# Two more split pairs a tile, and another order of the first tiles, in a three-layer interaction kernel

**Trace summary.** One profiled execution on the slowest core, in us unless ns is written; L12 is line 12 of the kernel. 1 busy time (PEld: TensorE's weight loads), 2 busy tenths in 40 slices (PEclk: granted clock), 3 DMA queues, 4 the chain that ended last, 5 costly groups with the idle time before them and its releaser, 6 DMA issues.

```text
span 1307.9 us, 12596 instructions
## 1 busy us (share of the span) xinstructions
PE 1238.1 (95%) x4188; PEld 771.6 (59%) x4188; DVE 1117.2 (85%) x964; ACT 675.0 (52%) x774; POOL 996.0 (76%) x612
## 2 busy tenths in 40 slices
PE   0569999999999999999999999999999999999998
PEld 0336666666666666666665666666665666666656
DVE  1559999999995999999995999999997799999881
ACT  1225556655545655555555555556654456655542
POOL 6848888888885888888885888888886688855552
PEclk9879999999999999999999999999999999999998
DMA  6976777676675676666775566777775477674300
GB/s 207 313 258 229 262 276 255 251 249 243 223 242 199 230 256 233 240 226 237 244 276 218 179 235 229 249 276 256 257 258 191 148 276 263 243 263 169 131 30 1
DMA packets 82306, 295.03 MB, mean 226 GB/s; under 512 B 11567, under 2 KB 21551, under 8 KB 56512
## 3 DMA queue, kind: packets, MB, share of 16 engines
q1 hardware_dynamic: 72000, 291.58, 61.8%
q0 software_dynamic: 10240, 2.64, 2.5%
HBM read 291.55 MB, written 52.24 MB: 263 GB/s over the span
## 4 chain that ended last, share of the span: by engine, by line
PE 91%; DMA 4%; SPq 1%; ACT 1%; issue 1%; POOL 1%; DVE 0%; ACTq 0%; DVEq 0%
PE z_ps L368 21%; PE z_ps L376 18%; PE z_ps L390 18%; PE z_ps L377 16%; PE z_ps L347 14%; DMA x0t<-gathered 2%; PE spare_ps L422 1%; PE spare_ps L413 1%; PE spare_ps L411 1%; DMA right_sb<-x0t 1%; POOL gathered L306 1%; PE spare_ps L412 1%; ACT high L585 1%; DMA x0c<-x0t 1%; DMA x0t<-x0t 1%
## 5 line engine op out<-in xcount | busy, mean ns | idle before, releaser
L317 POOL TENSOR_TENSOR low<-kept,high 128x1024 fp32r<-128x1024 f32 x288 | 689.1, 2406 | 211.5 <-ACT high L585 152.6
L498 DVE TENSOR_TENSOR kept<-x_rows,z_ps 128x1024 f32<-128x1024 f32 x448 | 532.5, 1212 | 65.1 <-ACT z_ps L588 65.1
L585 ACT ACTIVATE high<-kept 128x1024 fp32r<-128x1024 f32 x288 | 305.3, 1060 | 226.9 <-DVE kept L498 214.5
L376 PE MATMUL z_ps<-high,w_high 128*128 128x512 f32 x960 | 404.8, 422 | 9.7 <-ACT high L585 9.7
L377 PE MATMUL z_ps<-high,w_low 128*128 128x512 f32 x960 | 378.9, 395 | 0.0
L306 POOL DMA_INDIRECT gathered<-in_table,index_sb x320 | 306.7, 958 | 84.2 <-issue 67.7
L390 PE MATMUL z_ps<-low,w_high 128*128 128x512 f32 x960 | 350.0, 443 | 0.4 <-POOL low L317 0.4
L368 PE MATMUL z_ps<-kept,w_whole 128*128 128x512 f32 (+1 forms) x640 | 309.1, 600 | 14.2 <-DVE kept L498 14.2
L508 DVE TENSOR_TENSOR low<-passing_ps,high 128x1024 fp32r<-128x1024 f32 x192 | 234.1, 1219 | 61.2 <-ACT high L585 48.9
L390 PEld LDWEIGHTS z_ps<-low,w_high 128*128 128x128 f32 x960 | 175.5, 188 | 119.6 <-issue 86.8
L347 PE MATMUL z_ps<-right_sb,w_sb 120*128 120x512 f32 (+1 forms) x448 | 199.8, 597 | 40.4 <-DVE right_sb L518 40.4
(11 more groups left out here) (22 smaller groups left out, 152.2 us busy)
## 6 DMA issues: line engine op xcount, KB each, us to landing
x_rows<-x0c SPq DMA_DIRECT2D x160, 1024.0 KB, 5.4
right_sb<-x0t SPq DMA_DIRECT2D x32, 1792.0 KB
x0c<-x0t SPq DMA_DIRECT2D x64, 640.0 KB, 5.9
left_sb<-x0t SPq DMA_DIRECT2D x96, 80.0 KB
x0t<-x0t SPq DMA_DIRECT2D x32, 234.0 KB, 3.1
gathered<-in_table,index_sb POOLq DMA_INDIRECT x320, 3.2
x0t<-gathered SPq DMA_DIRECT2D x32, 80.0 KB, 9.0
kept<-in_w_split SPq DMA_DIRECT2D x1, 1024.0 KB, 10.8
```

What stands on the lines that cost most here:

```text
L317: nc.gpsimd.tensor_tensor(low_of(k, la, j), product_of(k, la, j), high_of(k, la, j).bitcast(f32), ALU.subtract).then_inc(s_low_gpsimd[la], 1)
L376: nc.tensor.matmul(z, w_high[la][0:p, 2 * i + n, :], moving, start=(j == 0 and n == 0), stop=False)
L498: nc.vector.tensor_tensor(product_of(k, la, j), rows, xk, ALU.mult).then_inc(s_prod[la], 1)
L585: nc.scalar.activation(high_of(k, la, j), product_of(k, la, j), ACT.Copy).then_inc(s_high[la], 1)
```

**Starting point.**

| what | before |
|---|---|
| time, median of 3 | 1309.44 us (1308.65 to 1310.09) |
| profiled execution, its own time | 1309.73 us |
| its span in the trace | 1307.9 us |
| TensorE (PE) busy | 1238.1 us, 95% |
| VectorE (DVE) busy | 1117.2 us, 85% |
| GpSimd (POOL) busy | 996.0 us, 76% |
| ScalarE (ACT) busy | 675.0 us, 52% |
| PE busy from 53 to 130 us | 64.19 of 77.00 us |
| PE busy from 600 to 636.66 us | 36.66 of 36.66 us |

**Task.**

```python
e = stack([tbl_f[ids[:, f]] for f in range(39)], axis=1)    # 1024 x 39 x 16
xk = x0 = e
for W, b in ((w0, b0), (w1, b1), (w2, b2)):                 # W: 39 x fk x 128
    z = relu(einsum('bhd,bkd,hks->bsd', x0, xk, W) + b[None, :, None])
    xk, rest = z[:, :64, :], z[:, 64:, :]                   # the last layer passes all of z on
    direct.append(rest)
z = sum(concatenate(direct, axis=1), axis=-1)
h = concatenate([z, dense_ctx], axis=1)
h = maximum(h @ W_top1 + b_top1, 0); h = maximum(h @ W_top2 + b_top2, 0)
y = h @ W_top3
```

**Change tried.** The two strings KINDS give the kind of each pair. In layer 1 the ninth pair goes from W to P, in layer 2 the first from W to D; three whole pairs a tile are left. The seven gathers that stood behind GpSimd's low part of pair 6 of layer 1 stand behind that of pair 8, and gathers run three tiles ahead, not four. In the loop of the sync queue the rows of tile k+2 are stored, repeated, loaded as sides and copied one after the other; before, the sides of tile k+2 were loaded and then the rows of tile k+3 stored, repeated and copied. At the start the sides of tile 0 are loaded before its copies, tile 1 is stored, repeated and loaded by ScalarE's queue, and the pair products of tile 2 come behind layer 2 of tile 0, not ahead of it. The weights that are split are staged in x0_rows, not in kept.

```diff
+AHEAD = 3
-KINDS = {1: "PDPDPDPWWW", 2: "WPDPWPDPDP"}
-GATHERS_BEHIND = {1: {6: 7}, 2: {1: 1, 3: 1, 5: 1}}
+KINDS = {1: "PDPDPDPWPW", 2: "DPDPWPDPDP"}
+GATHERS_BEHIND = {1: {8: 7}, 2: {1: 1, 3: 1, 5: 1}}
...
-        stage = kept[:, :, :, :].rearrange("p r n c -> p (r n c)")
+        stage = x0_rows[:, 1:QUAD_RING, :, :].rearrange("p r c s -> p (r c s)")
...
-            store(0)
-            repeat(0)
+            store(sp, 0)
+            repeat(sp, 0)
+            sides(sp, 0)
             copy(0)
-            sides(0)
             sp.wait_ge(s_w0_ready, 1)
-            for q in range(QUADS):
+            spread(0, 0)
+            sp.wait_ge(s_w_low, 2)
+            for q in range(1, QUADS):
                 spread(0, q)
+            sp.wait_ge(s_written[1], 16)
+            copy(1)
...
-            for k in (1, 2):
-                store(k)
-                repeat(k)
-                copy(k)
-                if k == 1:
-                    sides(1)
             for k in range(TILES):
                 if k + 2 < TILES:
-                    sides(k + 2)
-                if k + 3 < TILES:
-                    store(k + 3)
-                    repeat(k + 3)
-                    copy(k + 3)
+                    store(sp, k + 2)
+                    repeat(sp, k + 2)
+                    sides(sp, k + 2)
+                    copy(k + 2)
                 for q in range(QUADS):
                     spread(k + 1, q)
...
-            for k in range(4):
+            for k in range(AHEAD):
                 for g in range(GATHERS):
                     gather(k, g)
...
-                            gather(k + 4, g)
+                            gather(k + AHEAD, g)
...
                 layer(k, 1)
                 if k == 0:
                     pair_products(1)
-                pair_products(k + 2)
-                if k > 0:
+                else:
+                    pair_products(k + 2)
                     sums(k - 1)
                 layer(k, 2)
+                if k == 0:
+                    pair_products(2)
...
-                if k == 0:
-                    take_left(1)
-                take_left(k + 2)
+                take_left(k + 2 if k > 0 else 1)
                 take_z1(k)
...
+                if k == 0:
+                    take_left(2)
...
             take_left(0)
+            store(act, 1)
+            repeat(act, 1)
+            sides(act, 1)
             act.wait_ge(s_columns, 16)
             take_z0(0)
```

More of the change, by code:

```diff
@@ L144, in build @@
         s_gathered = [sem(f"rows_gathered{n}") for n in range(GATHERED_RING)]
-        s_written = sem("rows_written_to_scratch")
-        s_repeated = sem("rows_repeated")
+        s_written = [sem(f"rows_written_to_scratch{n}") for n in range(2)]
+        s_repeated = [sem(f"rows_repeated{n}") for n in range(2)]
         s_copied = [sem(f"row_copies_written{n}") for n in range(4)]
@@ L194, in low_of, with store, repeat, sides @@
             return low[:, slot(SPLIT, LOW_RING, k, (la, j)), :, :]
-        stage = kept[:, :, :, :].rearrange("p r n c -> p (r n c)")
+        stage = x0_rows[:, 1:QUAD_RING, :, :].rearrange("p r c s -> p (r c s)")
         split_stage = {1: stage[:, 0:2 * n_split[1] * SIZE], 2: stage[:, 2 * n_split[1] * SIZE:2 * (n_split[1] + n_split[2]) * SIZE]}
+        def store(queue, k):
+            n = k % GATHERED_RING
+            queue.wait_ge(s_gathered[n], 16 * GATHERS * (k // GATHERED_RING + 1))
+            queue.dma_start(rows_of(k, 0, OWN_ROWS).rearrange("(p x) -> p x", p=GATHER),
+                            gathered[:, n, :, :].rearrange("p g d -> p (g d)")).then_inc(s_written[k % 2], 16)
+        def repeat(queue, k):
+            queue.wait_ge(s_written[k % 2], 16 * (k // 2 + 1))
+            piece = FIELDS * COLS // 16
+            after, once = rows_of(k, OWN_ROWS, SCRATCH_ROWS), rows_of(k, 1, OWN_ROWS)
+            queue.dma_start(bass.AP(after.tensor, after.offset, [[piece, 16], [FIELDS * COLS, REPEATS], [1, piece]]),
+                            bass.AP(once.tensor, once.offset, [[piece, 16], [0, REPEATS], [1, piece]])).then_inc(s_repeated[k % 2], 16)
+        def sides(queue, k):
+            queue.wait_ge(s_repeated[k % 2], 16 * (k // 2 + 1))
+            if k >= 2:
+                queue.wait_ge(s_mm[0], k - 1)
+            for n in range(BLOCKS):
+                part = slice(OWN_ROWS * n, OWN_ROWS * (n + 1))
+                queue.dma_start(left_sb[part, k % 2, :], rows_of(k, 0, OWN_ROWS).rearrange("(h c) -> h c", c=COLS)).then_inc(s_sides[k % 2], 16)
+            start = rows_of(k, 0, SCRATCH_ROWS)
+            windows = bass.AP(start.tensor, start.offset, [[COLS, 128], [BLOCKS * COLS, SPREAD], [1, COLS]])
+            queue.dma_start(right_sb[:, k % 2, :, :], windows).then_inc(s_sides[k % 2], 16)
         block = ctx.enter_context(nc.Block())
@@ L203, in _ @@
         def _(sp):
[L204 to L217, removed]
             def copy(k):
@@ L225, in copy @@
                     sp.dma_start(x0c[k, :, half * a:half * (a + 1), :].rearrange("q n c -> n q c"), quads).then_inc(s_copied[k % 4], 16)
[L227 to L237, removed]
             def spread(k, q):
@@ L304, in gather @@
                 if g == 0 and k >= GATHERED_RING:
-                    pool.wait_ge(s_written, 16 * (k - GATHERED_RING + 1))
+                    pool.wait_ge(s_written[k % 2], 16 * ((k - GATHERED_RING) // 2 + 1))
                 nc.gpsimd.indirect_dma_start(
```

**Predicted.** GpSimd was to become the limit of a steady tile at 36.3 us, in place of TensorE. From 1309.4 us, 5 us for the steady tiles and 14 us for the start came off: 1290 us, between 1273 and 1306 us.

**Outcome.** New time over old: 1.018, so slower.

The changed kernel takes 1332.26 us (median of 4 runs, 1328.30 to 1336.46); before, 1309.60 us. The ratio is 1.018, 95% interval 1.0154 to 1.0205: slower by 1.8%, and outside the range that was given. The profiled execution took 1336.46 us, its span is 1334.7 us.

A forecast was written before the change was run, and what follows sets the result against it.

The forecast's parts named there:

- a gain of 5 us in the steady loop: Steady tiles: GpSimd's limit less the cost of the row loads leaves 0 to 0.4 us a tile, 5 us in all.
- The step on the pairs: Steady tiles: making two whole pairs split takes 0.68 us a tile off TensorE, 22 us over 32 tiles.
- The step on GpSimd: Steady tiles: a tenth low part fills GpSimd to 36.3 us, above TensorE's 35.98 us; a tile gains some 0.3 us.
- The step on the loads: Steady loop: gathers three tiles ahead and the tighter order of row loads take part of the 0.3 us gain a tile.
- its strongest way to the other side: Steady loop: row loads reach ScalarE and VectorE too late, period about 37.5 us, 1320 us; chance of slower 0.10.
- The step on the first tiles: Start: TensorE's 11.4 us wait in tile 0 nearly goes, first contraction some 5 us earlier; together about 14 us.

**Why the prediction was wrong.**

**The main cause.** The change made the kernel slower by 1.8% (1309.60 to 1332.26 us) because in the steady loop the sides of a tile (the rows in left_sb and right_sb that layer 0's pair products are made of) are now loaded too late, and VectorE, which got one more operation a tile, has no time left to absorb that. With the loads of the steady loop put back to their old order and the gathers to four tiles ahead, all else as changed, the kernel took 1307.89 us: 24.4 us less. With the gathers alone put back to four tiles ahead it took 1330.51 us, so that the order made the difference. With the old kinds of pairs under the new order it took 1301.67 us, and with old kinds and old order, only the new start kept, 1301.31 us. The late loads thus cost 24 us together with the new pairs and 0.4 us, within the noise, without them. The prediction counted a gain of 5 us in the steady loop; measured against the kernel with the new start alone, pairs and loads together cost 31.0 us there.

**The chain that makes the loads late.** In both orders the sides stand in the sync queue behind five loads of x0_rows, each of which waits for VectorE's layer 2. In the old order their rows have been stored and repeated a tile earlier, and they go out at once, 15.4 us after VectorE's first product of layer 2. In the new one the store (3.33 us) and the repeat (3.83 us) come first, at that place, and the sides started 24.1 us after that product. They landed at 651.7 us in the tile looked at, when ScalarE had waited 2.3 us and VectorE 2.9 us, and the next layer 2 could begin only after the pair products and the sums. From one first product of layer 2 to the next that was 38.6 us, where a tile had taken 36.66 us before. With the old kinds under the new order the same way round took 36.47 us in the tile looked at, just under 36.66 us; VectorE's new operation alone adds 1.13 us to it, as the five loads take that much longer to be released. No run has the late loads with one of the two new pairs alone, so that it is VectorE's and not GpSimd's new operation that makes them dear rests on this reading of the rows.

**The step on the pairs: two split pairs take 0.68 us a tile off TensorE, and only GpSimd stands in the way.** This step failed for one pair of the two. The ninth pair of layer 1, split alone (with the new start and the old loads), made a tile 36.32 us, 0.34 us less, exactly the 1.71 us of a whole pair less the 1.37 us of a split one, and the kernel took 1290.54 us. The first pair of layer 2, split alone, made a tile 37.24 us, 0.58 us more, and 1319.34 us. Where the prediction asked what else would bind, it looked at GpSimd and priced this pair at nothing on VectorE. Its low part is one more operation there, 1.13 us from start to start, and VectorE's part of a tile closes a round: layer 2 and most of the next layer 1 on VectorE, the rounding on ScalarE, TensorE's last pairs, and back. This round was about 36.11 us (worked out, 37.24 - 1.13), hidden 0.55 us behind TensorE's 36.66 us. With the larger of the two, all four combinations come out, where the loads have the old order:

| new pairs | TensorE alone | VectorE's round | tile measured |
|---|---|---|---|
| none | 36.66 | 36.11 | 36.66 |
| ninth of layer 1 | 36.32 | 35.77 | 36.32 |
| first of layer 2 | 36.32 | 37.24 | 37.24 |
| both | 35.98 | 36.90 | 36.90 |

The first and the second column are sums (each pair takes 0.34 us off TensorE, the ninth pair also off the TensorE part of the round); 36.66 and 37.24 are measured and went into them, 36.32 and 36.90 are measured and did not.

What misled was TensorE's busy time: it was busy in 36.66 of 36.66 us, and the chain that ended last was 91% TensorE, which says which engine is the limit but not how near the next one is. VectorE's 85% of the span was no warning either, as it is a mean over all stages; in the same 36.66 us of the steady loop VectorE was busy for 34.71 us. The Trainium skill, Perfetto Trace Analysis, section "Identifying the Most-Contended Engine", warns that the busy share of matmuls is no good measure of how close a kernel is to the roofline, because pipelined instructions look smaller in the trace. Here the busy share of TensorE misled too, but the other way: in the kernel that took 37.24 us a tile TensorE's rows are busy for 36.89 us of it, where as many split and whole pairs took 36.32 us in the kernel with the other pair split.

**The step on GpSimd: it becomes the limit at 36.3 us a tile.** With both pairs split and the loads in time a tile took 36.90 us, and VectorE's round, not GpSimd, set that: with the same ten low parts and ten gathers, tiles of 36.32 us were reached with the ninth pair of layer 1 alone. There TensorE was busy for 36.33 of 36.33 us, and over two tiles GpSimd waited for other engines for only 1.2 us, so it was nearly full but did not decide. The 36.3 us was a fair sum; whether GpSimd would hold a tile there with both pairs split is not shown, as the longer round came first.

**The step on the loads: they cost part of 0.3 us a tile.** Badly undersized: with both new pairs a plain tile (one without the perceptron) takes 37.98 us in the mean under the new order and 36.90 us under the old one, 1.1 us more. The prediction named this as its strongest way to the other side, with a tile of about 37.5 us and 1320 us, but gave it one chance in ten. It laid the blame on gathers a tile later as well; with gathers four tiles ahead and all else as changed, the kernel still took 1330.51 us. The order in the queue is the cause. The step that was missing is to follow one tile's sides from the instruction that releases the queue to VectorE: the repeat (3.1 us) and VectorE's work were in the trace of before. The store took 9.0 us there, behind other loads, so that its 3.33 us could not be read from it.

**The step on the first tiles: they gain 14 us.** Right in direction, twice too large. The new start alone is worth 6.9 us (1308.22 to 1301.31 us). In the profile of that kernel the first contraction came 4.5 us earlier (40.24 to 35.74 us), about as was said, and TensorE's wait of 11.43 us in tile 0 did go. But a wait of 3.57 us came into tile 1, the waits earlier in tile 0 grew from 5.8 to 8.2 us, and TensorE's work from the first contraction to the next took 30.24 us at a mean granted clock of 0.82, in place of 26.54 us at 0.89. The last of these need not be the change's doing: tile 3 came 6.4 us ahead in this profile and up to 10.6 us ahead in those of other kernels with the new start.

**What to carry to other kernels.**

When work is moved off the limiting engine, write down for the second engine the whole round that it closes over two tiles (its own operations, the hand-overs, and the tail on the limiting engine), and compare it with the period; an engine that is busy for 85% of the span may be busy for 34.71 of 36.66 us in the stage that counts, and have half a microsecond left. When DMA issues are put in another order, follow one tile's data from the wait that releases the queue to the engine that needs it: a load that stands behind loads released by the same engine that will use it becomes a part of that engine's round. Price each part of a change with that round, as here one of two like-looking edits gained 0.34 us a tile and the other lost 0.58.

**What the runs showed of the hardware that was not expected.**

A store of 80 KB took 3.33 us when issued 2.1 us after the start of the issue of the last 1 MB load in the same queue, and 4.71 us when issued 0.6 us after it: counted from the issue of that load, the store landed after 5.45 and 5.27 us, so that issuing it earlier gained next to nothing. What it followed was the landing of that load: 0.2 to 0.4 us after it in all 26 tiles between 200 and 1200 us of both kernels.

The steady state is also very exact: with the loads in time, plain tiles (those without the perceptron) repeat within a few hundredths of a microsecond, but for one tile, so that a change of 0.3 us a tile can be read from a single profile. With both pairs split and the late loads they spread from 36.90 to 39.95 us.
